# A layer of a graph network is skewed by one block of nodes, and GpSimd's outer products move to VectorE

## The diff under test

The loop over the blocks is skewed by one: each turn first multiplies block b-1's scalar outer products (VectorE) and its y (TensorE), then reads and sums block b, and then does the rest of block b-1. The vector outer products of block b-1 and their two additions leave GpSimd and are made by VectorE, between its comparisons for block b and the update u of block b-1. VectorE and TensorE read two values from the table per block in place of three. ScalarE's copies are put in the same order; they are otherwise unchanged. The buffers are unchanged.

```diff
@@ all engines but SyncE @@
-        def source_regs(eng, b):
+        def source_regs(eng, b, first=False):
             return [eng.value_load(tab_s[0:1, row, ds(b, 1)], min_val=lo, max_val=hi)
-                    for row, lo, hi in ((0, 1, T), (1, 0, 2 * T), (2, 0, T * P))]
+                    for row, lo, hi in ((0, 1, T), (1, 0, 2 * T), (2, 0, T * P))[:3 if first else 2]]
@@ GpSimd @@
-                    with pool.Fori(0, NB) as b:
-                        pool.wait_ge(z["zT_ps"], b * NG + NG)
-                        pool.wait_ge(z["ax"], b + 2)
-                        for i in range(3):
...
-                            pool.tensor_tensor(zv[:, i, :].rearrange("p (u v) -> p u v", v=V),
-                                               xv.unsqueeze(2).broadcast_to([P, V, V]),
-                                               mv.unsqueeze(1).broadcast_to([P, V, V]), ALU.mult)\
-                                .then_inc(z["z_v"], 1)
-                        for i in range(2):
-                            pool.wait_ge(z["z_v"], b * 5 + 3 + i)
-                            pool.tensor_tensor(zv[:, 0, :], zv[:, 0, :], zv[:, 1 + i, :], ALU.add)\
-                                .then_inc(z["z_v"], 1)
@@ ScalarE: taken = copies x and the sum, turned = copies their transposes @@
+                    taken(0)
+                    with act.Fori(1, NB) as b:
+                        turned(b - 1)
+                        taken(b)
+                        products(b - 1)
+                    turned(NB - 1)
+                    products(NB - 1)
@@ TensorE: read = sums the messages, halves = transposes and y @@
-                        n, base, _ = source_regs(pe, b)
-                        pe.wait_ge(z["axT"], b + 1)
+                        n, base = source_regs(pe, b)
...
+                    read(0)
+                    with pe.Fori(1, NB) as b:
+                        halves(b - 1)
+                        read(b)
+                        products(b - 1)
+                    halves(NB - 1)
+                    products(NB - 1)
@@ VectorE: read = comparisons, outer = scalar outer products, update = u @@
+                def vectors(b):
+                    dve.wait_ge(z["zT_ps"], b * NG + NG)
+                    for i in range(3):
+                        v.tensor_tensor(zv[:, i, :].rearrange("p (u v) -> p u v", v=V),
+                                        cols(x_all, b, S + V * i, V).unsqueeze(2).broadcast_to([P, V, V]),
+                                        cols(conv_all, b, S + V * i, V).unsqueeze(1).broadcast_to([P, V, V]),
+                                        ALU.mult).then_inc(z["z_v"], 1)
+                    for i in range(2):
+                        dve.wait_ge(z["z_v"], b * 5 + 3 + i)
+                        v.tensor_tensor(zv[:, 0, :], zv[:, 0, :], zv[:, 1 + i, :], ALU.add)\
+                            .then_inc(z["z_v"], 1)
...
+                read(0)
+                with dve.Fori(1, NB) as b:
+                    outer(b - 1)
+                    read(b)
+                    vectors(b - 1)
+                    update(b - 1)
+                outer(NB - 1)
+                vectors(NB - 1)
+                update(NB - 1)
```

More of the change, by code:

```diff
@@ L487, in _ @@
                     with sp.Fori(0, NB) as b:
-                        n, base, start = source_regs(sp, b)
+                        n, base, start = source_regs(sp, b, True)
                         with sp.Fori(0, n) as i:
@@ L601, in _ @@
                     barrier(pool, "pool")
-                    z = bsem
-                    with pool.Fori(0, NB) as b:
-                        pool.wait_ge(z["zT_ps"], b * NG + NG)
-                        held()
-                        pool.wait_ge(z["ax"], b + 2)
-                        held()
-                        for i in range(3):
-                            xv = x_all[:, ds(b, 1), S + V * i:S + V * i + V].rearrange("p o u -> p (o u)")
-                            mv = conv_all[:, ds(b, 1), S + V * i:S + V * i + V].rearrange("p o u -> p (o u)")
-                            pool.tensor_tensor(zv[:, i, :].rearrange("p (u v) -> p u v", v=V),
-                                               xv.unsqueeze(2).broadcast_to([P, V, V]),
-                                               mv.unsqueeze(1).broadcast_to([P, V, V]), ALU.mult)\
-                                .then_inc(z["z_v"], 1)
-                        for i in range(2):
-                            pool.wait_ge(z["z_v"], b * 5 + 3 + i)
-                            held()
-                            pool.tensor_tensor(zv[:, 0, :], zv[:, 0, :], zv[:, 1 + i, :], ALU.add)\
-                                .then_inc(z["z_v"], 1)
                     barrier(pool, "pool")
@@ L797, in _, with taken @@
                     z = bsem
-                    with act.Fori(0, NB) as b:
+                    def taken(b):
                         act.wait_ge(z["axT_ps"], b + 1)
@@ L805, in _, with turned @@
                             .then_inc(z["ax"], 1)
+                    def turned(b):
                         act.wait_ge(z["axT_ps"], b + 2)
@@ L808, in _, with products @@
                         nc.scalar.activation(xsT[0:S, 0, :], banks[0][0:S, 0:2 * P], ACT.Copy).then_inc(z["axT"], 1)
+                    def products(b):
                         for q in range(NG):
@@ L1040, in transposed, with read @@
                         last.then_inc(z["zT_ps"], 1)
-                    with pe.Fori(0, NB) as b:
-                        n, base, _ = source_regs(pe, b)
-                        pe.wait_ge(z["axT"], b + 1)
+                    def read(b):
+                        n, base = source_regs(pe, b)
                         mm(banks[0][:, 256:256 + D], zeros_bf[:, 0:P], zeros_bf[:, 0:D], start=True, stop=False)
@@ L1056, in _, with halves @@
                             .then_inc(z["agg_ps"], 1)
+                    def halves(b):
                         pe.wait_ge(z["ax"], b + 2)
@@ L1286, in bilinear, with cols, read @@
                 q1 = sems[1]
[L1287 to L1292, removed]
+                def cols(t, b, c0, n):
+                    return t[:, ds(b, 1), c0:c0 + n].rearrange("p o c -> p (o c)")
+                def read(b):
+                    n, base = source_regs(dve, b)
                     v.tensor_scalar(node_id[:, :], iota[:, :], blk128[:, ds(b, 1)], None, ALU.add).then_inc(z["nid"], 1)
@@ L1305, in bilinear, with outer @@
                                 .then_inc(q1["hot_ready"][a], 1)
+                def outer(b):
                     dve.wait_ge(z["ax"], b + 2)
@@ L1310, in bilinear, with update @@
                         v.tensor_tensor(zs[:, p, :].rearrange("p (u v) -> p u v", v=S),
-                                        cols(x_all, 16 * p, 16).unsqueeze(2).broadcast_to([P, 16, S]),
-                                        cols(conv_all, 0, S).unsqueeze(1).broadcast_to([P, 16, S]), ALU.mult)\
+                                        cols(x_all, b, 16 * p, 16).unsqueeze(2).broadcast_to([P, 16, S]),
+                                        cols(conv_all, b, 0, S).unsqueeze(1).broadcast_to([P, 16, S]), ALU.mult)\
                             .then_inc(z["z_s"], 1)
+                def vectors(b):
[9 more added lines that the diff above has]
+                            .then_inc(z["z_v"], 1)
+                def update(b):
                     dve.wait_ge(z["y_ps"], b + 2)
@@ L1319, in bilinear @@
                                 ps[:, 2048 + 1024 * h:3072 + 1024 * h].rearrange("p (w r) -> p w r", r=V),
-                                cols(by, S + V * i, V).unsqueeze(1).broadcast_to([P, V, V]), ALU.mult)
+                                cols(by, b, S + V * i, V).unsqueeze(1).broadcast_to([P, V, V]), ALU.mult)
                         last.then_inc(z["y_used"] if i == 2 else bil_own, 1)
@@ L1330, in bilinear @@
                         dve.wait_ge(bil_own, b * 7 + (5 if i == 2 else 2 * i + 2))
-                    v.scalar_tensor_tensor(upd[:, 0, :], cols(x_all, 0, D), 2.0, cols(self_all, 0, D), ALU.mult,
+                    v.scalar_tensor_tensor(upd[:, 0, :], cols(x_all, b, 0, D), 2.0, cols(self_all, b, 0, D), ALU.mult,
                                            ALU.add).then_inc(bil_own, 1)
@@ L1336, in bilinear @@
                     dve.wait_ge(z["out"], b + 2)
-                    v.tensor_tensor(cols(x_all, S, 3 * V), upd[:, 0, S:D], upd[:, 1, S:D], ALU.add)\
+                    v.tensor_tensor(cols(x_all, b, S, 3 * V), upd[:, 0, S:D], upd[:, 1, S:D], ALU.add)\
                         .then_inc(bil_own, 1)
-                    v.tensor_tensor(cols(x_all, 0, S), upd[:, 0, 0:S], banks[3][:, P:P + S], ALU.add)\
+                    v.tensor_tensor(cols(x_all, b, 0, S), upd[:, 0, 0:S], banks[3][:, P:P + S], ALU.add)\
                         .then_inc(z["done"], 1)
```

## What the kernel has to compute

```python
agg = jax.ops.segment_sum(msg, row, num_segments=n)
a0 = agg[:, :64]
a1 = agg[:, 64:].reshape(n, 32, 3)
xs = node_features[:, :64]
xv = node_features[:, 64:].reshape(n, 32, 3)
u0 = einsum('nu,nv,uvw->nw', xs, a0, Wu_ss) * INV64 + einsum('nui,nvi,uvw->nw', xv, a1, Wu_vv) * (INV_SQRT3 * INV32)
u1 = einsum('nu,nvi,uvw->nwi', xs, a1, Wu_sv) * INV_SQRT2048 + einsum('nui,nv,uvw->nwi', xv, a0, Wu_vs) * INV_SQRT2048
u0 = u0 + xs @ Lu_s * INV8
u1 = u1 + einsum('nui,uw->nwi', xv, Lu_v) * INV_SQRT32
return node_features + concatenate([u0, u1.reshape(n, 96)], axis=-1)
```

## Where the time went without the edit

| what | before |
|---|---|
| time, median of 3 | 5814.2 us (5809.68 to 5814.25) |
| the profiled execution, its own time | 5816.03 us |
| its span in the profile | 5814.3 us |
| 2337 to 3574 us of the span (this part of the second layer): TensorE busy | 915.57 us |
| same stretch: VectorE busy | 838.63 us |
| same stretch: ScalarE busy | 182.61 us |
| same stretch: GpSimd busy | 346.21 us |
| same stretch: granted TensorE clock | 0.81 |

### Its profile

One profiled execution on the slowest core, in us unless ns is written; L12 is line 12 of the kernel. 1 busy time (PEld: TensorE's weight loads), 2 busy tenths in 40 slices (PEclk: granted clock), 3 DMA queues, 4 the chain that ended last, 5 costly groups with the idle time before them and its releaser, 6 DMA issues.

```text
span 5814.3 us, 111276 instructions
## 1 busy us (share of the span) xinstructions
PE 4399.4 (76%) x22963; PEld 2659.7 (46%) x22964; DVE 3041.0 (52%) x7542; ACT 1669.6 (29%) x5267; POOL 3470.6 (60%) x3399
## 2 busy tenths in 40 slices
PE   3788888876666665777777777787888768888887
PEld 2444444445545544455554554333333334545454
DVE  5566665643333333666666666444444444444444
ACT  1333333332222222111111112333333313444443
POOL 0777777717777777222222221677777727777776
PEclk7888988887787777788888787889888969999999
DMA  2232222222222222222222221222222212222222
GB/s 73 71 72 71 72 71 71 72 90 79 80 79 79 80 80 75 77 68 68 61 63 61 66 68 35 64 69 69 69 69 70 69 37 70 70 70 70 70 70 72
DMA packets 317013, 405.64 MB, mean 70 GB/s; under 512 B 124600, under 2 KB 227752, under 8 KB 316856
## 3 DMA queue, kind: packets, MB, share of 16 engines
q0 software_dynamic: 156288, 267.35, 17.4%
q1 hardware_dynamic: 155158, 135.00, 8.7%
q10 hardware_dynamic: 5538, 3.00, 0.2%
HBM read 319.26 MB, written 85.77 MB: 70 GB/s over the span
## 4 chain that ended last, share of the span: by engine, by line
issue 18%; POOL 16%; DVE 11%; DMA 7%; PE 5%; DVEq 2%; SPq 1%; POOLq 1%; ACT 0%; ACTq 0%
POOL gathered L582 16%; DMA gathered<-msgs 4%; DVE ebuf L1310 4%; DMA idx_slot<-in_src_t 3%; DVE upd L1327 3%; PE ps L1051 3%; DVE agg_in L1317 2%; PE ps L880 1%; DVEq L338 1%; DVE attr L1301 1%; PE ps L881 0%; PE ps L934 0%; SPq L435 0%; PE ps L902 0%; SPq L499 0%
## 5 line engine op out<-in xcount | busy, mean ns | idle before, releaser
L582 POOL DMA_INDIRECT gathered<-table,idx_slot x2448 | 2333.4, 953 | 1060.9 <-issue 1050.2
L771 ACT ACTIVATE ebuf<-ps,mask_k 128x96 f32<-128x96 f32 (+1 forms) x3030 | 752.8, 340 | 1050.7 <-PE ps L927 1030.7
L564 POOL DMA_INDIRECT msgs<-gathered,idx_slot x808 | 788.0, 975 | 359.3 <-issue 174.6
L934 PE MATMUL ps<-ebuf 128*128 128x448 f32 (+1 forms) x1512 | 806.1, 617 | 198.2 <-DVE ebuf L1441 84.7
L1465 DVE TENSOR_TENSOR ebuf<-ps,gathered 128x256 f32<-128x256 f32 x606 | 257.1, 424 | 1149.1 <-POOLq L580 1054.8
L916 PE MATMUL ps<-w,hidT 64*128 64x192 f32 (+1 forms) x4872 | 731.3, 365 | 4.4 <-ACT hidT L697 4.4
L613 POOL TENSOR_TENSOR aggT<-x_all,conv_all 128x1024 f32 x75 | 190.2, 2560 | 887.7 <-ACT conv_all L804 887.7
L916 PEld LDWEIGHTS ps<-w,hidT 64*128 64x128 f32 (+1 forms) x4872 | 543.3, 199 | 347.1 <-issue 272.5
L927 PE MATMUL ps<-ebuf 128*32 128x320 f32 x4848 | 464.3, 456 | 253.8 <-DVE ebuf L1475 253.6
L1470 DVE TENSOR_TENSOR ebuf<-ps,gathered 128x384 f32<-128x384 f32 x1212 | 613.1, 547 | 0.0
L908 PE MATMUL ps<-attr,w 128*128 128x256 f32 (+1 forms) x1224 | 529.3, 516 | 39.8 <-DMA attr<-in_a8T 16.4
(11 more groups left out here) (303 smaller groups left out, 5220.0 us busy)
## 6 DMA issues: line engine op xcount, KB each, us to landing
gathered<-msgs SPq DMA_DIRECT2D x244, 322.0 KB, 3.1
gathered<-table,idx_slot POOLq DMA_INDIRECT x2448
ebuf<-table SPq DMA_DIRECT2D x202, 75.0 KB, 1.9
msgs<-gathered,idx_slot POOLq DMA_INDIRECT x808, 2.4
table<-ebuf SPq DMA_DIRECT2D x25, 400.0 KB, 2.3
attr<-in_a16T SPq DMA_DIRECT2D x408, 16.0 KB
attr<-in_a8T SPq DMA_DIRECT2D x408, 8.0 KB
table<-row_out SPq DMA_DIRECT2D x75, 80.0 KB, 1.6
```

The lines of the kernel that those rows point to most:

```text
L564: pool.indirect_dma_start(msgs[:, :], bass.IndirectOffsetOnAxis(ap=idx_slot[:, s0:s0 + 1], axis=0), gathered[:, h, j, :], None).then_inc(q ...
L582: pool.indirect_dma_start(gathered[:, h, j, 0:D], None, table[l][:, :], bass.IndirectOffsetOnAxis(ap=idx_slot[:, h * BT + j:h * BT + j + 1 ...
L771: last = nc.scalar.activation(stage[:, a, c1:c1 + V * m].rearrange("p (m c) -> p m c", c=V), win_chunks[:, c0:c0 + step * (m - 1) + 1:step ...
L934: mm(ps_node[:, 0:wagg], s2[:, a, :], stage[:, a, 0:wagg], start=False, stop=False)\
```

## A guess before measuring

VectorE was taken to set the pace, at 50.2 us a block; 7.0 + 2.4 + 0.7 + 1.3 - 6.3 = 5.1 us a block, 127 us over some 25 blocks, gave 5687 us, range 5645 to 5735.

## On the chip

Run time went down by 2.4%.

The changed kernel takes 5676.54 us (median of 4 runs, 5670.82 to 5681.69) against 5814.23 us for the kernel before: a ratio of 0.9761 with a 95% interval of 0.9745 to 0.9778. That is 137.7 us less.

A forecast was written before the change was run, and what follows sets the result against it.

The forecast's parts named there:

- the table reads: Before a block's comparisons on VectorE: one table read of three leaves the idle 2.45 us, gaining about 0.7 us a block.
- the shorter waits around the comparisons: VectorE's comparisons start with rows there and TensorE fresh from y: perhaps 1.3 of 10.4 us of waits a block goes.
- Contention with GpSimd: VectorE's scalar outer products: 3.0 us each was read as contention with GpSimd's products; without it, about 1.22 us each.
- its largest term: VectorE's four scalar outer products go from 11.93 to 4.9 us a block, a gain of 7.0 us.
- the five operations that VectorE takes over: Vector operations added on VectorE, 5 x 1.22 us and their waits: a cost of 6.3 us a block.
- The wait for the sum: VectorE's wait for the sum to come back goes, as the next block's comparisons lie between: 2.4 us a block.
- TensorE takes nothing back: TensorE has 36.6 us of work a block, under the new 45, and ends before VectorE needs its last products.
- The rival: Scalar products' 3.0 us belongs to their form: vector ones cost 15 us, kernel near 6080 us; chance of slower 0.04.
- The upper part of the range: Up to 5735 us, for TensorE dropping to a lower clock in its waits between comparisons.

## Review

### Why the prediction was right, and which steps of it missed

**The main cause.** The gain comes mainly from the skew, not from relieving GpSimd. With the new order alone, GpSimd keeping its products, the kernel took 5699.65 us against 5818.67 before, 119.0 us less. With the move alone, the old order kept, it took 5775.11 us, 43.6 us less. Both together give a ratio of 0.9761, some 138 us. The skew hides the 2.44 us wait for the block's sum and the 2.45 us in which VectorE reads the block's values from the table, 4.9 us a block less 0.46 of new idle time, some 110 us in 25 blocks. With GpSimd's products kept, the new order also lets them start 5 us ahead of the four scalar products and so cover less of them (9.52 us in place of 11.93 for the four); 1.6 us of that are lost again on an addition of 96 columns that now runs beside GpSimd (1.85 us in place of 0.26). On top of the move the skew is worth about 95 us (5775.11 against 5679.6). On top of the skew the move adds only about 20 us (5699.65 against the same 5679.6, which is the changed kernel with one table read more, timed on the same chip as the other two; with two reads it took 5676.54).

**The time and the direction.** I forecast 5687 us, between 5645 and 5735; it is 5676.54. The net gain per block was forecast as 5.1 us and came out as 5.71. That closeness is in part luck, for two terms were off and cancel: the table reads brought 2.45 us less 0.46 of new idle time where 0.7 was counted, 1.3 more, and the shorter waits around the comparisons, counted as 1.3, brought nothing.

**Contention with GpSimd: right.** The forecast read the 3.0 us of a scalar outer product as the cost of GpSimd's work beside it, and put it at 1.22 us without. It is 1.22 us (4.63 for four, where 4.9 was forecast). With GpSimd's products left out of the kernel before and VectorE's code untouched, the four also took 4.63 us in place of 11.93. In the skewed kernel that keeps GpSimd's products, the same instruction takes from 1.21 us to 3.38 us, with the median at 2.93. The Trainium skill, page SBUF — State Buffer, section Who interferes with whom, says that a DVE (VectorE) instruction with two SBUF inputs contends with a GpSimd instruction that reads SBUF, and that one with at most one SBUF input does not, outside the 2-port perf modes. The traces agree on both: of the update's products, which have one side in PSUM, the first two of a block ran beside GpSimd's last addition in the kernel before and took 1.21 us each, and without GpSimd they took 1.22.

**Its weight: large, but nearly paid back.** The forecast called this its largest term, 7.0 us, and set 6.3 against it for the five operations that VectorE takes over, 0.7 net. Measured are 7.3 us gained and 5.9 spent, 1.4 net by the durations, and 43.6 / 25 = 1.7 us a block in the kernel that makes the move alone. In the new order GpSimd's work overlaps the scalar products less (9.52 us for the four), so the move is worth less still: 45.25 us a block without it, 44.48 with it.

**The wait for the sum: right.** The forecast had its 2.4 us a block go. Before, VectorE waited 61.4 us in all for ScalarE's copy of the sum; in the changed kernel one wait of 2.3 us is left.

**Table reads: the step that was too small.** The forecast counted one dropped read of three, 0.7 us. The full 2.45 us before node_id went. It was not the dropping: with the third read put back the kernel took 5679.6 us against 5676.54 with two, a ratio to the kernel before of 0.976 against 0.9761. The reads now run while VectorE still computes the scalar outer products, so all of them are hidden. I had priced what the diff removes and overlooked what now stands in front of it.

**Shorter waits around the comparisons: the step that failed.** I expected 1.3 us a block, because TensorE would come "fresh from y". The waits are 266.1 us in all against 261.2 before. First the start of y on TensorE in the changed kernel, then stretches of that kernel (busy time of each engine, then granted clock, DMA share, GB/s): the idle time ahead of y, y, the pause, and the start of the sums.

```profile
2893.22 3.75 PE L1064 MATMUL ps<-wu_sv,xsT 64*128 64x512 f32 x4 [2.81 <-DVE agg_in L1341]
```

```profile
2890.40:2893.20 2.80, 0.01 (x1) 0.01 (x1) 2.73 (x4) 0.52 (x2) 0.00 (x0) 0.91 0.00 0
2893.20:2900.60 7.40, 7.38 (x9) 2.44 (x9) 6.63 (x8) 0.00 (x0) 0.00 (x0) 0.50 0.00 0
2900.60:2903.50 2.90, 0.07 (x1) 0.00 (x0) 2.28 (x5) 0.00 (x0) 0.00 (x0) 0.50 0.00 0
2903.50:2906.00 2.50, 2.44 (x9) 2.44 (x10) 0.45 (x1) 0.00 (x0) 0.00 (x0) 0.50 0.00 0
```

The clock fell from 1.00 while TensorE idled ahead of y. TensorE ran y at 0.50, the lower of its two levels (1.2 GHz), and began the sums at it: it was not fresh from y. Its matmuls of the first six buffers took 10.24 us, against 10.23 before. With VectorE making the comparisons ahead of the scalar products, the pause between y and the sums was gone and they still began at 0.50, so that pause is not the cause. Of the waits, 106.3 us are for TensorE, most of them in that slow start, and 144.9 us for messages to arrive, which the change does not touch. In all seven kernels of this comparison the waits lie between 261 and 266 us.

**TensorE takes nothing back: right.** In each turn of the changed kernel it is through with its last products and then stands idle for 2.8 us until VectorE has read the old y. The upper part of the range was for a lower clock in its waits; the granted clock of the stretch was 0.81 before and after.

**The rival: did not happen.** Had the 3.0 us belonged to the form of the operation, the kernel would have ended near 6080 us. The vector products on VectorE took 1.22 us each, not 3.

### What to carry to other kernels

Price a skew by the waits that stand on the busiest engine between two blocks, register loads included: all of them can go under the work that the new order puts in front of them, whether or not the diff touches them. Price a move from GpSimd to VectorE as the difference of what VectorE is slowed and what it takes over; here 7.3 against 5.9 us. If the new order already takes part of the overlap away, the move is worth less: 20 us behind the skew, 43.6 without it. And when one long stage gets shorter, look for the next wait: with GpSimd's products left out and the order kept, 3.19 of 7.3 us turned into a wait for y.

### What the runs showed of the hardware

Beside GpSimd, a product of VectorE with both inputs in SBUF ended about its own length after an instruction of GpSimd's ended. VectorE's last three scalar products of one block in the kernel with the new order and GpSimd's products kept:

```profile
2909.39 7.79 DVE L1340 TENSOR_TENSOR ebuf<-x_all,conv_all 128x1024 f32 x3
```

GpSimd's two additions of that block ended at 2911.7 and 2915.0 us. The first of these products ended at 2912.8 and the second at 2916.05, each 1.1 us later, and the third, with GpSimd idle, took 1.21 us in all. That each product waited for a whole instruction of GpSimd's is read from these times and was not tested by itself.

Matmuls that follow each other without a gap did not keep the clock up. In the kernel before, TensorE is busy in 5.19 of 7.00 us of the sums (2900 to 2907) and in 0.79 of the next 1.70, all at 1.00. Then y starts, at 1.00, and the clock falls within it, while TensorE is busy all the time. Stretches of that kernel, all within y (columns as above):

```profile
2909.60:2911.40 1.80, 1.80 (x3) 0.41 (x2) 1.80 (x2) 0.00 (x0) 1.80 (x2) 1.00 0.70 189
2911.40:2913.20 1.80, 1.80 (x4) 0.47 (x3) 1.80 (x1) 0.00 (x0) 1.80 (x2) 0.87 0.45 159
2913.20:2916.00 2.80, 2.80 (x5) 0.73 (x4) 2.80 (x2) 0.00 (x0) 2.62 (x2) 0.50 0.00 0
```

In the changed kernel y, busy in 7.38 of 7.40 us, did not raise the clock from 0.50 either. Why these matmuls leave the clock low was not tried.

And y took the same time at either level. Weight loads of the kernel before, in the timeline of PEld:

```profile
2909.70 0.20 PEld L1066 LDWEIGHTS ps<-wu_sv,xsT 64*128 64x128 f32 x1 [0.64 <-issue]
2910.56 0.20 PEld L1066 LDWEIGHTS ps<-wu_sv,xsT 64*128 64x128 f32 x1 [0.66 <-issue]
...
2913.14 0.30 PEld L1066 LDWEIGHTS ps<-wu_vs,xsT 64*128 64x128 f32 x1 [0.66 <-issue]
2913.99 0.30 PEld L1066 LDWEIGHTS ps<-wu_vs,xsT 64*128 64x128 f32 x1 [0.56 <-issue]
```

They start 0.86 us apart at a granted clock of 1.00 and 0.85 us apart at 0.50. In these matmuls the clock is not what sets the pace. Their moving operand is read with a stride of 32 columns; whether that is the reason was not tried. The Trainium skill, page TensorE: Matmul & The Clock Gate, section What's actually happening, says that the gate is set by how busy TensorE has been recently. Here it was busy in the record throughout and the clock fell all the same, so busy time in a profile, where the ends of matmuls are modelled, does not tell by itself which level will be granted.
